# A decoder layer with routed experts on one core: later tiles listed group by group, the last group's work and the low parts put in another order

## The edit

The later tiles are listed in two runs: first, for each expert, the whole or partly filled tiles that the groups 0 to 2 still need, then the tiles that only group 3 adds. With 17 early tiles, the first 31 tiles (`EARLY + MIDDLE`) hold all rows of the groups 0 to 2. SP loads the results of these groups, in two halves for each group (one for each of the two experts of a token), as soon as 31 tiles are sent, and those of group 3 after all are. The list of the later tiles so needs tables of 16 instead of 8 columns.

The rest of the change moves work. `list_early` and the shift of the logits of three groups go into slot 32 of DVE; `cross(3,0)` and `cross(3,1)` stand behind the slots 32 and 33 on PE; the three `shared_up`, `shared_down(0)`, `(1)` and `x2_turn(3)` follow them before the tile loop, `shared_down(2)`, `route(3)` and `rank(3)` at its head; `shared_up(3)` and `shared_down(3)` stand behind iterations 8 and 11. The four `hidden_lo` and `x2_lo(3)` move from POOL to DVE, `tile_y` from DVE to ACT. All eight sends of group 3 stand ahead of the first `send_y` on POOL, and the pads are written one by one between the loads of tiles 7 to 14. `weigh` is made in two parts, for three groups within the tile loop and for the last ahead of its third group's sums. Of the last group's four tiles ACT applies the norm to two and DVE to two, and they are written out as two halves.

```diff
+ALONE = 14
+MIDDLE = (((G - 1) * 2 * GROUP - EARLY * P) + NE * (P - 1)) // P
+PAD_AFTER = 7
...
-        sdn_bank = [bank[6:8]] * G
+        sdn_bank = [bank[6:8], bank[4:6], bank[2:4], bank[6:8]]
...  SyncE
+                if i == PAD_AFTER:
+                    sp.wait_ge(pads_ready, 1)
+                if PAD_AFTER <= i < PAD_AFTER + NE:
+                    pad = sp.value_load(pad_row[0:1, i - PAD_AFTER:i - PAD_AFTER + 1], min_val=0,
+                                        max_val=NE * REGION - P)
+                    sp.dma_start(xg_dram[bass.ds(pad, P), :], blank[:, :]).then_inc(padded, 16)
...
+            def load_y(g):
+                src = y_dram[slices(g, 2 * GROUP), :].rearrange("(t p c) d -> c p t d", p=P, c=2)
+                for c in range(2):
+                    sp.dma_start(yg[g][c], src[c]).then_inc(in_y[g][c], 16)
+
+            for b in range(YR):
+                sp.wait_ge(y_sent[b], 16 * len(range(b, EARLY + MIDDLE, YR)))
+            for g in range(G - 1):
+                load_y(g)
             for b in range(YR):
                 sp.wait_ge(y_sent[b], 16 * len(range(b, TILES, YR)))
...
+            load_y(G - 1)
...  GpSimd
-            hidden_lo(0)
-            hidden_lo(1)
-            hidden_lo(2)
+            send(3)
             for i in range(TILES):
                 send_y(i)
-                if i == 1:
-                    x2_lo(3)
-                if 7 <= i < 11:
-                    send(3, slices(i - 7, 2))
-                if i == 13:
-                    hidden_lo(3)
...  TensorE
                 if i == 0:
-                    pe.wait_ge(o_added, 2 * UNITS)
+                    pe.wait_ge(shared_added, 4)
...
-            behind[SLOTS] = [lambda: shared_up(0)]
+            behind[SLOTS] = [lambda: cross(G - 1, 0)]
+            behind[SLOTS + 1] = [lambda: cross(G - 1, 1)]
             all_slots(slot, behind)
+            shared_up(0)
             shared_up(1)
-            cross(G - 1, 0)
             shared_up(2)
-            cross(G - 1, 1)
+            shared_down(0)
+            shared_down(1)
+            x2_turn(G - 1, 0)
+            x2_turn(G - 1, 1)
             pe.wait_ge(ex_split, len(STAGED))
             pe.wait_ge(lists_ready, 1)
-            filler = {0: lambda: shared_down(0), 3: lambda: (x2_turn(G - 1, 0), x2_turn(G - 1, 1)),
-                      5: lambda: route(G - 1), 8: lambda: rank(G - 1), 12: lambda: shared_down(1),
-                      13: lambda: shared_down(2), 14: lambda: shared_up(G - 1), 17: lambda: shared_down(G - 1)}
+            filler = {0: lambda: rank(G - 1), 8: lambda: shared_up(G - 1), 11: lambda: shared_down(G - 1)}
             experts = {}
             tile_turn_x(0)
             tile_turn_x(1)
+            shared_down(2)
+            route(G - 1)
...  ScalarE
+            def tile_y(i):
+                act.wait_ge(t_down_done, i + 1)
+                if i >= YR:
+                    act.wait_ge(y_sent[i % YR], 16 * (i // YR))
+                nc.scalar.activation(yt[:, i % YR, :], t_down[i % 2][:, 0:D], ACT.Copy).then_inc(yt_ready, 1)
...
-            behind[SLOTS] = [lambda: shared_hidden(0)]
+            behind[SLOTS + 1] = [lambda: take_cross(G - 1, 0), lambda: weights_exp(slice(0, TOK // P - GT)),
+                                 lambda: take_cross(G - 1, 1)]
             all_slots(slot, behind)
+            shared_hidden(0)
             shared_hidden(1)
-            take_cross(G - 1, 0)
             shared_hidden(2)
-            take_cross(G - 1, 1)
+            take_x2(G - 1, 0)
+            take_x2(G - 1, 1)
             tile_x_hi(0)
             tile_x_hi(1)
...
+                if i >= 2:
+                    tile_y(i - 2)
+                if i == 8:
                     shared_hidden(G - 1)
...  VectorE
+            small[SLOTS] = lambda: itertools.chain(places(G - 2), list_early(), shift_logits(most))
             all_slots(lambda s: slot(s, inside, small), behind)
             stats1(G - 1)
-            flush(itertools.chain.from_iterable(itertools.zip_longest(root(0), list_early())))
+            flush(root(0))
             norm1(G - 1)
             add_cross(G - 1)
+            hidden_lo(0)
+            stats2(G - 1)
+            hidden_lo(1)
+            flush(root(1))
+            norm2(G - 1)
+            hidden_lo(2)
+            add_shared(0)
+            add_shared(1)
+            x2_lo(G - 1)
             tile_x_lo(0)
             tile_x_lo(1)
...
+            add_shared(2)
+            flush(best_two(G - 1))
+            parts = iter(())
+            for i in range(TILES + 1):
                 if i + 2 < TILES:
                     tile_x_lo(i + 2)
-                    drip(parts, 2)
+                    drip(parts, 3)
                 if 0 <= i - 1 < TILES:
                     tile_h_lo(i - 1)
-                    drip(parts, 2)
-                if i >= 2:
-                    tile_y(i - 2)
-                    drip(parts, 2)
...
+                if i == 0:
+                    flush(places(G - 1))
+                    parts = list_later()
                 if i == 7:
                     flush(parts)
+                    parts = itertools.chain(weigh(most), shift_logits(last_four))
+                if i == 9:
+                    hidden_lo(G - 1)
...
             for g in range(G):
-                dve.wait_ge(in_y[g], 16)
+                if g == G - 2:
+                    flush(weigh(last_four))
                 for c in range(2):
+                    dve.wait_ge(in_y[g][c], 16)
                     for j in range(GT):
...
             shift_mean(G - 1)
+            apply(G - 1, (G - 1) % 2, range(GT // 2, GT)).then_inc(x3_half, 1)
```

More of the change, by code:

```diff
@@ L124, in decoder_program @@
         sel_col = sb("sel_col", [P, 2])
-        pad_f = sb("pad_f", [P, NE])
+        top = sb("top", [P, 2 * NE])
+        runs = sb("runs", [P, 2 * NE])
+        start = sb("start", [P, 2 * NE + 1])
+        gap = sb("gap", [P, 2 * NE])
         pad_base = sb("pad_base", [P, NE])
@@ L409, in _ @@
                 sp.dma_start(dst, xacc[:, slices(g, GT), 0:D]).then_inc(out_done, 16)
-            sp.wait_ge(out_done, 16 * G)
+            for half in range(2):
+                sp.wait_ge((x3_ready, x3_half)[half], (G, 1)[half])
+                dst = out[slices(2 * (G - 1) + half, GROUP // 2), :].rearrange("(t p) d -> p t d", p=P)
+                sp.dma_start(dst, xacc[:, slices(2 * (G - 1) + half, GT // 2), 0:D]).then_inc(out_done, 16)
+            sp.wait_ge(out_done, 16 * (G + 1))
         @block.gpsimd
@@ L510, in x2_lo, with send @@
                                             ).then_inc(x2_split, 1)
[L512 to L519, removed]
+            def send(g):
                 if g == 0:
@@ L522, in send @@
                 pool.wait_ge(place_ready, g + 1)
-                for c in range(part.start, part.stop):
+                for c in range(2 * GT):
                     i, j = divmod(c, GT)
@@ L1404, in list_later @@
[L1404 to L1405 removed]
+                at = issue(nc.vector.tensor_tensor(summed2, upto[:, :, :],
+                                                   runs[:, :].unsqueeze(1).to_broadcast([P, wide, wide]), ALU.mult))
                 yield
                 dve.wait_ge(dve_step, at)
[L1408 to L1411 removed]
+                at = issue(nc.vector.tensor_reduce(ends[:, :], summed2, AX.X, ALU.add))
@@ new lines, in list_later @@
+                yield
+                dve.wait_ge(dve_step, at)
+                nc.vector.tensor_tensor(start[:, 0:wide], top[:, :], ends[:, :], ALU.subtract)
+                at = issue(nc.vector.tensor_tensor(mark2[:, :, :],
+                                                   tile_no[:, here].unsqueeze(2).to_broadcast([P, n, wide]),
+                                                   ends[:, :].unsqueeze(1).to_broadcast([P, n, wide]), ALU.is_ge))
+                yield
+                dve.wait_ge(dve_step, at)
@@ new lines, in list_later @@
+                yield
+                dve.wait_ge(dve_step, at)
+                nc.vector.tensor_reduce(target_f[:, here], marked2[:, :, :], AX.X, ALU.add)
+                at = issue(nc.vector.tensor_tensor(tile_e[:, here], tile_e[:, here], tile_base[:, here], ALU.add))
+                yield
+                dve.wait_ge(dve_step, at)
+                nc.vector.tensor_copy(list_e[:, here], tile_e[:, here])
+                nc.vector.tensor_scalar(target_f[:, here], target_f[:, here], start[:, 0:1], float(P), ALU.add, ALU.mult)
@@ L1412, in list_later @@
+                at = issue(nc.vector.scalar_tensor_tensor(out=tile_base[:, here], in0=tile_e[:, here],
+                                                          scalar=float(REGION), in1=tile_row[:, here], op0=ALU.mult,
+                                                          op1=ALU.add))
                 yield
@@ L1504, in _ @@
+            stats2(G - 1)
[6 more added lines that the diff above has]
+            x2_lo(G - 1)
             tile_x_lo(0)
             tile_x_lo(1)
-            stats2(G - 1)
```

(6 more changed lines are left out.)

225 lines of the change are left out of this document (118 added, 107 removed).

## What the kernel has to compute

```python
x = layernorm(x + causal_attention(x))            # 16 heads of 64, batch of 16 sequences
x = layernorm(x + cross_attention(x, ctx))        # mask leaves one key per query: out = (ctx @ Wv) @ Wout + b
logits = x @ gate_w.T                             # 8 experts
w, e = top_k(softmax(logits), 2); w = w / w.sum() # two experts for each token
y = sum_c w[c] * (silu(x @ up_w[e[c]] + up_b) @ down_w[e[c]] + down_b)
shared = silu(x @ sh_up_w + sh_up_b) @ sh_down_w + sh_down_b
out = layernorm(x + y + shared)
```

## Baseline

| what | us |
|---|---|
| median of 3 runs | 535.56 (534.47 to 536.03) |
| the profiled execution | 533.35 |
| its span | 531.6 |
| what lies around the span | 1.75 |
| PE busy, of the span | 454.5 (86%) |
| DVE busy | 334.5 (63%) |
| ACT busy | 273.0 (51%) |
| POOL busy | 179.5 (34%) |

### One profiled run, no edit

One profiled execution on the slowest core, in us unless ns is written; L12 is line 12 of the kernel. 1 busy time (PEld: TensorE's weight loads), 2 busy tenths in 40 slices (PEclk: granted clock), 3 DMA queues, 4 the chain that ended last, 5 costly groups with the idle time before them and its releaser, 6 DMA issues.

```text
span 531.6 us, 11085 instructions
## 1 busy us (share of the span) xinstructions
PE 454.5 (86%) x3599; PEld 399.4 (75%) x3599; DVE 334.5 (63%) x1381; ACT 273.0 (51%) x862; POOL 179.5 (34%) x179
## 2 busy tenths in 40 slices
PE   6999989999999999999999998666999799997000
PEld 5887878888898888898888787555899688997000
DVE  4376585556975556975556976384666346665595
ACT  2685547647667557667556756513342144343033
POOL 2995560400000320003184234561055443445000
PEclk8999999999999999999999997987999999999555
DMA  7711222301000111001033211102134422331813
GB/s 246 271 62 41 89 83 74 88 1 41 1 1 2 41 41 41 2 1 41 22 108 91 60 41 41 50 31 60 41 91 161 141 71 90 114 108 70 316 43 115
DMA packets 24414, 40.33 MB, mean 76 GB/s; under 512 B 3119, under 2 KB 13379, under 8 KB 24355
## 3 DMA queue, kind: packets, MB, share of 16 engines
q1 hardware_dynamic: 19404, 27.88, 17.0%
q0 software_dynamic: 3408, 9.34, 4.7%
q10 hardware_dynamic: 1547, 2.40, 1.4%
HBM read 26.98 MB, written 12.63 MB: 75 GB/s over the span
## 4 chain that ended last, share of the span: by engine, by line
PE 71%; DVE 13%; ACT 10%; DMA 3%; issue 2%; POOL 1%; SPq 0%; ACTq 0%; POOLq 0%; DVEq 0%
PE bank L261 16%; PE bank L263 14%; PE bank L262 14%; PE bank L724 5%; PE bank L686 5%; PE bank L697 4%; ACT probs L984 3%; PE bank L746 3%; DVE xacc L1548 2%; PE bank L855 2%; PE bank L767 2%; PE bank L845 1%; DVE stats L1230 1%; DVE ot_lo L1191 1%; PE bank L869 1%
## 5 line engine op out<-in xcount | busy, mean ns | idle before, releaser
L984 ACT ACTIVATE probs<-probs,negmax 128x128 f32<-128x128 f32 x256 | 99.7, 393 | 49.8 <-DVE negmax L1166 49.8
L261 PE MATMUL bank<-w_hi,ot_hi 128*128 (+1 forms) x284 | 83.2, 293 | 9.6 <-ACT qkv L955 5.0
L262 PE MATMUL bank<-w_lo,ot_hi 128*128 (+1 forms) x284 | 80.6, 284 | 0.0
L263 PE MATMUL bank<-w_hi,ot_lo 128*128 (+1 forms) x284 | 80.2, 282 | 0.0
L1166 DVE CUSTOM_DVE_ANT_0 probs<-bank,mask 128x128 f32<-128x128 f32 x256 | 61.0, 284 | 22.3 <-PE bank L686 22.3
L261 PE MATMUL bank<-xt_hi,w_hi 128*128 128x512 f32 x144 | 62.7, 435 | 5.8 <-DVE xt_lo L1137 2.2
L261 PEld LDWEIGHTS bank<-w_hi,ot_hi 128*128 128x128 f32 x284 | 54.2, 191 | 13.9 <-ACT qkv L955 7.3
L530 POOL DMA_INDIRECT y_dram<-qkv,w_raw x39 | 38.0, 975 | 70.9 <-DVE qkv L1448 69.3
L947 ACT ACTIVATE qkv<-bank,cols 128x512 f32<-128x512 f32 x64 | 42.5, 681 | 30.5 <-PE bank L263 30.5
L262 PE MATMUL bank<-xt_lo,w_hi 128*128 128x512 f32 x144 | 57.7, 400 | 0.0
L263 PE MATMUL bank<-xt_hi,w_lo 128*128 128x512 f32 x144 | 57.6, 400 | 0.0
(11 more groups left out here) (180 smaller groups left out, 1084.5 us busy)
## 6 DMA issues: line engine op xcount, KB each, us to landing
qkv<-xg_dram SPq DMA_DIRECT2D x39, 129.0 KB, 2.1
ex_raw<-in_w_experts SPq DMA_DIRECT2D x18, 256.0 KB, 2.6
w_raw<-in_w_quads SPq DMA_DIRECT2D x10, 256.0 KB, 6.1
xacc<-in_x SPq DMA_DIRECT2D x4, 512.0 KB, 3.7
ex_raw<-in_w_cross SPq DMA_DIRECT2D x4, 512.0 KB, 3.3
w_raw<-in_ctx_t_in ACTq DMA_DIRECT2D x4, 512.0 KB, 3.7
qkv<-y_dram SPq DMA_DIRECT2D x2, 1024.0 KB, 10.6
out<-xacc SPq DMA_DIRECT2D x4, 512.0 KB, 2.9
```

The lines of the kernel that those rows point to most:

```text
L261: pe.matmul(o, a_hi, b_hi, start=first, stop=False)
L262: pe.matmul(o, a_hi, b_lo, start=False, stop=False)
L263: return pe.matmul(o, a_lo, b_hi, start=False, stop=last)
L984: nc.scalar.activation(tile, tile, ACT.Exp, scale=-1.0, bias=negmax[:, s.par, h, j:j + 1], accum_out=sums[:, s.par, h, j:j + 1]).then_inc( ...
```

## On the chip

Faster: a run takes 3.7% less time than it did.

The changed kernel takes 514.36 us (median of 10 runs, 513.00 to 517.96) against 534.93 us (10 runs of the kernel before beside them, 531.80 to 537.15): a ratio of 0.9625, 95% interval 0.9596 to 0.9654. The forecast was 515.1 us. The profiled execution took 514.11 us, with a span of 512.4; before, 533.35 and 531.6.

What follows compares the result with a forecast made beforehand. PE was taken to bound the kernel to 489.0 us, then result travel and DVE's sums. PE's section saves 11.0 us and the end 9.5: 20.5 off 535.56 gives 515.1 us, range 510 to 524.

Steps and rivals of the forecast that it cites:

- The end: After the tile loop: sums start 10.2 us sooner as loads are hidden, less 1.7, plus 1.0: 9.5 us won.
- The seven steps of `weigh`: On DVE, for the last four tiles, now ahead of the third group's sums: 1.7 us added.
- PE's waits: PE's idle time from 338.6 us to its last tile, counted anew: 11.0 us, where it was 19.5.
- the last output product: On PE after cross(3,0) fills it to about 340.9: a 1.8 us wait for DVE's low part.
- the second turn: On PE before the tile loop: 2.9 us wait for the first tile's low part, until about 370.6 us.
- `add_cross` 2.2: On DVE's chain for the last group: this instruction takes 2.2 us and ends at 355.1 us.
- 2.3 us of small gaps: PE's small waits of today that lack the causes removed by the change; 2.3 us remain.
- The clock: PE, behind two close waits of 2.5 and 2.9 us: one fall, 5.0 us at half speed, 2.5 us lost.
- The bound of 5.0 for two falls: Upper bound for PE's loss if its granted clock drops twice: 5.0 us; the lower bound was 0.
- PE's work proper: PE's busy time from 338.6 us to its last tile, without the slow clock's extra: 125.9 us, unchanged by the change.
- Moved work: Sends, pads, later list steps and ACT's result copies in the tile loop: all under cover, tiles still 2.30 us.
- The sum: Whole kernel: 11.0 us from PE's section plus 9.5 from the end, 20.5 us saved; span 511.1, median 515.1 us.

Runs made afterwards that it cites:

- experiment 1: Changed kernel, but SP again waits for all 39 tile results before loading any: 521.90 us, 0.9756 of the kernel before.
- experiment 3: Changed kernel with the low parts of the shared expert's first three groups moved back from DVE to POOL: 514.79 us, 0.9617 of the kernel before.
- experiments 4 and 5: Two edits to the changed kernel between PE's first two tile turns: 22 matmuls into an unread bank, 512.65 us; or shared_down(2) moved there, 510.42 us.
- experiment 6: Changed kernel with shared_down(2) between PE's first two tile turns and rank(3), with DVE's places(3), one iteration later: 508.88 us, once more 509.70 us.
- experiment 2: Changed kernel with the copy of a tile's result moved back from ACT to DVE: 516.19 us, 0.9646 of the kernel before.
- experiment 7: Changed kernel with list_early cut after seven steps, the rest behind the low part of the last output projection: 512.76 us, 0.9587 of before.
- 9: The kernel of experiment 8 plus 16 matmuls into an unread bank where PE waits for add_shared: 508.10 us, 0.9496 of the kernel before.
- experiment 8: Changed kernel with the edits of experiment 6 and experiment 7 together: 508.52 us, 0.9501 of the kernel before.

## Review

### Why the prediction came out as it did

**The end: right.** The sums start right behind DVE's last low part and wait for nothing, and experiment 1 shows that this is worth 8.8 us, taken away by itself. From their start to the end of the span the forecast implies 511.1 - (487.63 - 11.0) = 34.5 us; it was 34.25. The seven steps of `weigh` took 1.45 us (490.30 to 491.75) for a forecast of 1.7.

**PE's waits: right in sum, wrong in their parts.** Forecast 11.0, measured 141.0 - 130.17 = 10.8. Of the new ones (forecast in brackets), the last output product waited 1.6 (1.8), `x2_turn` 1.7 (2.5), the second turn 2.7 (2.9), `rank(3)` 1.0 (0.9), and `hidden_lo(0)` none (0.6). They came out smaller mainly because the term "`add_cross` 2.2" was mis-sized: it took 1.23. The row it was taken from lay beside POOL's low parts, and this very change removes those. Experiment 3 puts them back on POOL and the 2.20 is there again. DVE's chain ended its second `add_shared` at 365.6, not 367.1, and 1.0 of these 1.5 us is that term. Against that, the "2.3 us of small gaps" were some 3.8: the waits on the low parts of hidden rows (1.3) and on the last `add_shared` (0.7) were not foreseen.

**The clock: the step that failed.** "I take one fall and one stretch of 5.0 us at half: 2.5 lost." There were two falls, and 4.5 us lost. The first is where the prediction put it, behind the waits on `add_shared` and on the first tile's low part, and experiments 4 and 5 show that it doesn't come without the second of these; whether the second would do alone wasn't tried. The second lies behind `rank(3)`, where I priced the wait on `best_two` at its 0.9 us and nothing more; experiment 6 takes that wait away and the fall with it, twice. Taken over all profiles: the first fall is in all seven in which PE waits for `add_shared` and then idles between the turns (the changed kernel three times, experiments 1, 2, 3 and 7) and in none of the five where the idle time between the turns is filled or used (4, 5, 6 twice, 9); the second is in all nine with `rank(3)` behind iteration 0 and in none of 6 and 9. Experiment 8 is the exception to both, so neither wait is the only one that can bring a fall about. The bound of 5.0 for two falls was named but not taken. PE's work proper is 130.17 - 4.5 = 125.7 us, as forecast (125.9), so PE's section ended at 479.6 and not at 478.0.

**Moved work: hidden, but for the low parts of hidden rows named above (1.3 us).** A tile still takes 2.30 us, with the copy on either engine (experiment 2); of the loads none was waited for.

**The sum and the median.** The sum was 20.5 us, the tail shows 19.1: 1.6 too much from PE's section, less 0.25 at the end. Its profiled execution was to take 512.9 us and took 514.11. The median came out 0.7 us below the forecast all the same, because the 2.2 us by which the median of before lay above its profiled execution did not carry over (here 0.25). As far as the profiles show, that difference lies in the part ahead of slot 32, which varies from one execution to the next; a second error, of 1.9 us, covered the first, of 1.2. That the medians moved by 20.57 us where the sum had 20.5 is luck to that extent.

What stays open: how much of edit 7 a run of the whole kernel would show beside edit 6. What makes the part ahead of slot 32 vary by 5 us was not tried; the clock has a share in it. In the three profiles where the low part of slot 32 comes last (339.11 to 339.74 us) the mean granted clock is 0.89 in the first 30 us and 0.94 from 60 to 90; in the one where it comes first (334.45) it is 0.94 and 1.00.

### What to carry to other kernels

A duration read beside another engine's work holds only as long as that work stays there: if the change moves the neighbour too, take the price from a row without it. Where new waits of PE lie close together, price the clock behind each group of them, also behind a wait of 1 us with little work about it, and look for real work to put into the gap: here moving two calls took 6.4 us more off the tail. To compare kernels that share a long beginning, measure from the last instruction they have in common; that told 0.5 us where medians of six runs left 2.

### What the runs showed of the hardware

The length of a wait alone didn't tell whether the clock falls. A wait of 2.07 us was followed by 0.51 at once (experiment 8); one of 2.08 us in experiment 7, by a turn of x2 at full speed (1.06 us for its eight matmuls, against 1.94 in experiment 8) and a fall only with the next wait; waits of 1.7 us in experiments 4 to 6 by no fall, and one of 3.25 us before by none: the clock is 1.00 in it and on to 350.8 us. Small steps pay as much as large ones beside POOL: in experiment 3 an instruction of DVE on 4 columns took 1.21 us in place of 0.17 and ended with POOL's last subtraction (364.09 and 364.06), and `add_cross`, on 1024 columns, took 2.20 in place of 1.23.
